# Token rows scattered whole to expert slots, plain reads of expert tiles, and final sums shared by TensorE and VectorE

### What does this kernel compute?

```python
# x: (64, 256, 192) f32; T = 64*64 tokens after pooling
h = pooled_window_attention(x)             # 12 heads, q max-pooled by 4
h = h + relative_attention(layernorm(h))   # 12 heads, 64 positions
...
t = rmsnorm(layernorm(h)) * scale          # T = 4096 tokens of 192
g = t @ gate_w.T + gate_b                  # 16 experts
vals, idx = top_k(g, 4); w = softmax(vals) / 4
hh = swiglu(einsum('th,ehf->tef', t, w1) + b1)      # 2 * 192 wide
y = einsum('tei,eih->teh', hh, w2) + b2
h = h + layernorm(h) + 4 * sum_over_chosen_experts(w * y)
```

### What was edited?

Each token's row is now written four times, once for each chosen expert, by POOL's indirect DMA: 196 floats, with its place and weight behind the 192 values. The slots' rows are blanked and given harmless places during the first stage, in 33 pieces of 1.6 MB. The table, the gather of rows and the separate write of rows are gone. SyncE reads a tile of 128 slots with two plain transfers at a register's address; ACT copies its place and weight. In the final sums PE and ACT handle the even pieces, DVE the odd ones, POOL none.

```diff
-BLOCKS = E * NT + NTILE
+BLANK = 16 * 128
+SLOTS = E * T + BLANK
+PIECES = SLOTS // BLANK
+DONE, PLACE, WEIGHT, ROW = D, D + 2, D + 3, D + 4
+KEEP = 7
...
+                def clear(n):
+                    sp.wait_ge(s_away, n + min(n, 1) + 2)
+                    sp.dma_start(slots[n * BLANK:(n + 1) * BLANK, :].rearrange("(p s) w -> p s w", p=128),
+                                 blank[:, n % 2, :, :]).then_inc(s_blank[n % 2], 16)
                 for n in range(1, NT):
                     load(n)
-                sp.dma_start(table, a["table"]).then_inc(s_table, 16)
-                sp.wait_ge(s_zero, 1)
-                sp.dma_start(rows[T:T + 1, :], zero[:, :]).then_inc(s_table, 16)
-                sp.wait_ge(s_table, 16 * 2)
+                    clear(n - 1)
+                for n in range(NT - 1, PIECES):
+                    clear(n)
...
+                def fill_blank(n):
+                    if not 0 <= n < PIECES:
+                        return
+                    if n == 0:
+                        pool.wait_ge(s_w, W_ALL)
+                    if n < 2:
+                        nc.gpsimd.memset(blank[:, n, :, :].rearrange("p s w -> p (s w)"), 0.0).then_inc(s_away, 1)
+                        pool.wait_ge(s_away, 2 * n + 1)
+                    wait(pool, s_blank[n % 2], 16 * (n // 2))
+                    nc.gpsimd.tensor_scalar(blank[:, n % 2, :, PLACE], away[:, :], 1.0, float(n * BLANK),
+                                            ALU.mult, ALU.add).then_inc(s_away, 1)
...
-                def keep_row(n):
-                    if not here(n):
-                        return
-                    sp.wait_ge(s_row, n + 1)
-                    dst = rows[0:T, :].rearrange("(p t) n -> p t n", t=NT)
-                    sp.dma_start(dst[:, n:n + 1, 0:D], row[:, n % 2, 0:D].unsqueeze(1)).then_inc(s_rw[n % 2], 16)
-                    sp.dma_start(dst[:, n:n + 1, D:256], row[:, n % 2, 128:D].unsqueeze(1)).then_inc(s_rw[n % 2], 16)
...
-                    wait(act, s_rw[n % 2], 32 * (n // 2))
-                    nc.scalar.activation(row[:, n % 2, 0:D], hs[:, n % 2, :], ACT.Identity,
+                    wait(act, s_tt, n - KEEP + 1)
+                    wait(act, s_sc[n % KEEP], 16 * TOPK * (n // KEEP))
+                    nc.scalar.activation(row[:, n % KEEP, :, 0:D],
+                                         hs[:, n % 2, :].unsqueeze(1).broadcast_to([128, TOPK, D]), ACT.Identity,
                                          scale=r2[:, n % 2, 1:2]).then_inc(s_row, 1)
...
-                    nc.scalar.activation(power4[:, n % 2, :], less[:, n % 2, :], ACT.Exp,
+                    wait(act, s_ginv, n - 1)
+                    nc.scalar.activation(lw.entry[:, n, :, 1], less[:, n % 2, :], ACT.Exp,
...
-                    nc.gpsimd.tensor_tensor(lw.entry[:, n, :, 1], power4[:, n % 2, :],
-                                            ginv[:, n % 2, :].broadcast_to([128, TOPK]), ALU.mult)\
+                    pool.wait_ge(s_row, n + 1)
+                    nc.gpsimd.tensor_tensor(row[:, n % KEEP, :, PLACE:ROW], lw.entry[:, n, :, :],
+                                            ginv[:, n % 2, :].unsqueeze(1).broadcast_to([128, TOPK, 2]), ALU.mult)\
...
-                    nc.gpsimd.indirect_dma_start(table[:, :], bass.IndirectOffsetOnAxis(sloti[:, n, j:j + 1], 0),
-                                                 lw.entry[:, n, j, :], None).then_inc(s_sc, 16)
+                    nc.gpsimd.indirect_dma_start(slots[:, :], bass.IndirectOffsetOnAxis(sloti[:, n, j:j + 1], 0),
+                                                 row[:, n % KEEP, j, :], None).then_inc(s_sc[n % KEEP], 16)
...
-                for n in range(RAW, E):
-                    sp.wait_ge(s_wl, 2 * (n - RAW + 1))
-                    ew.load(sp, n)
+                sp.wait_ge(s_base, 1)
+                first_slot = []
+                for k in range(NTILE):
+                    if k % 8 == 0:
+                        _, values = nc.values_load_multi_w_load_instructions(
+                            base[0:1, k:k + 8], engines=[mybir.EngineType.SP], min_val=0, max_val=SLOTS - 128,
+                            skip_runtime_bounds_check_because="128 times a block's number, which is a sum of counts "
+                            "of at most 32 blocks per expert, at least 0, and of the tile's number")
+                        first_slot = list(values)
+                    wait(sp, s_x, k - 3)
+                    wait(sp, s_kept, 2 * (k - 3))
+                    part = bass.ds(first_slot[k % 8], 128)
+                    sp.dma_start(x[:, k % 4, 0:D], slots[part, 0:D]).then_inc(s_in[k % 4], 16)
+                    sp.dma_start(x[:, k % 4, D:260], slots[part, 128:ROW]).then_inc(s_in[k % 4], 16)
+                    n = k - 1
+                    if RAW <= n < E:
+                        sp.wait_ge(s_wl, 2 * (n - RAW + 1))
+                        ew.load(sp, n)
...
-                for n, many in enumerate((128, REST)):
-                    last = nc.tensor.matmul(psA[0][0:many, 2 * n:2 * n + 2], begun[:, n * 128:n * 128 + many],
-                                            left[:, :], start=True, stop=True)
-                last.then_inc(s_begun, 1)
+                nc.tensor.matmul(psA[0][0:1, 0:NTILE], left[:, 0:1], begun[:, :], start=True, stop=True)\
...
-                pe.wait_ge(s_bin, 32)
-                for m, bank in enumerate((psX[1], psF[1])):
-                    for n, many in enumerate((128, REST)):
-                        last = nc.tensor.transpose(bank[:, n * 128:n * 128 + many], blocks[0:many, n, :, m],
-                                                   ident[0:many, 0:many])
-                    last.then_inc(s_bt, 1)
-                pe.wait_ge(s_weight, 1)
...
+                    nc.scalar.activation(target[:, bass.ds(k.n, 1)], x[:, k.ring, 258:259], ACT.Copy).then_inc(s_kept, 1)
+                    nc.scalar.activation(weight[:, bass.ds(k.n, 1)], x[:, k.ring, 259:260], ACT.Copy).then_inc(s_kept, 1)
...
-                nc.vector.tensor_tensor(block_of[:, 0:1], psA[0][:, 0:1], ew.order[:, 0:1], ALU.add)\
-                  .then_inc(s_block, 1)
-                nc.vector.tensor_tensor(block_of[0:REST, 1:2], psA[0][0:REST, 2:3], ew.order[0:REST, 1:2], ALU.add)\
-                  .then_inc(s_block, 1)
+                nc.vector.scalar_tensor_tensor(out=base[:, :], in0=psA[0][0:1, 0:NTILE], scalar=128.0, in1=ew.order[:, :],
+                                               op0=ALU.mult, op1=ALU.add).then_inc(s_base, 1)
...
-                nc.vector.tensor_copy(target[:, :], psX[1][:, 0:NTILE]).then_inc(s_target, 1)
-                dve.wait_ge(s_target, 1)
-                nc.vector.tensor_scalar(source[:, :], target[:, :], 2, None, ALU.arith_shift_right).then_inc(s_shift, 1)
-                dve.wait_ge(s_shift, 1)
-                nc.vector.tensor_scalar(source[:, :], source[:, :], T, None, ALU.min).then_inc(s_source, 1)
-                dve.wait_ge(s_bt, 2)
-                nc.vector.tensor_copy(weight[:, :], psF[1][:, 0:NTILE]).then_inc(s_weight, 1)
...
-                pool.wait_ge(s_block, 2)
-                view = table[:, :].rearrange("(b s) f -> b (s f)", s=128)
-                for n, many in enumerate((128, REST)):
-                    nc.gpsimd.indirect_dma_start(
-                        blocks[0:many, n, :, :].rearrange("p s f -> p (s f)"), None, view,
-                        bass.IndirectOffsetOnAxis(block_of[0:many, n:n + 1], 0)).then_inc(s_bin, 16)
-                pool.wait_ge(s_source, 1)
-                def gather(k):
-                    if not k.on():
-                        return
-                    wait(pool, s_x, k.n - 3)
-                    nc.gpsimd.indirect_dma_start(x[:, k.ring, :], None, rows[:, :],
-                                                 bass.IndirectOffsetOnAxis(source[:, k.n:k.n + 1], 0))\
-                      .then_inc(s_in[k.ring], 16)
                 def send(k):
                     if not k.on():
                         return
+                    pool.wait_ge(s_kept, 2 * k.n + 1)
                     pool.wait_ge(s_out, k.n + 1)
                     nc.gpsimd.indirect_dma_start(places[:, :], bass.IndirectOffsetOnAxis(target[:, k.n:k.n + 1], 0),
                                                  y[:, k.ring, :], None).then_inc(s_sent[k.ring], 16)
 
-                for n in range(-4, NTILE + 3):
-                    gather(Slot(n + 4))
-                    send(Slot(n - 3))
+                for n in range(NTILE):
...
+                    if n % 2 == 0:
+                        sp.wait_ge(s_ha, n + 2)
+                    else:
+                        sp.wait_ge(s_sum, TOPK * (n // 2 + 1))
...
-            @block.gpsimd
-            def _(pool):
-                for n in range(NC):
-                    pool.wait_ge(s_in[n], 16)
-                    nc.gpsimd.tensor_tensor(part[n][:, :, 2, :], part[n][:, :, 2, :], part[n][:, :, 3, :], ALU.add)\
```

(134 more changed lines are left out.)

5 lines of the change are left out of this document (1 added, 4 removed).

### Where does the old version spend its time?

The page is one execution under the profiler, slowest core; times in us unless marked ns, Lnnn a source line. Parts: engine busy times, 40 slices in busy tenths (PEclk is TensorE's granted clock), DMA queues, the critical chain, the costliest instruction groups (busy, mean ns, idle before and its releaser), DMA issues. The chain is left out here.

```text
span 1357.8 us, 32396 instructions
## 1 busy us (share of the span) xinstructions
PE 1146.6 (84%) x9358; PEld 948.1 (70%) x9359; DVE 1040.9 (77%) x3159; ACT 776.7 (57%) x2309; POOL 832.4 (61%) x1115
## 2 busy tenths in 40 slices
PE   6999999999999979999999974176888888888830
PEld 4778878788787768888888863165766777776720
DVE  4888888888888627788988973177787878878748
ACT  3777777777777647677767751155444444444410
POOL 2555555555555423778878886433777777777734
PEclk8999999999999979989999975556999999999965
DMA  3111111111112035657666660244222222222338
GB/s 92 33 48 33 48 33 40 40 32 48 33 47 78 1 107 147 121 122 142 130 140 129 128 117 13 62 157 134 83 85 84 82 87 83 86 85 84 84 141 354
DMA packets 150435, 122.03 MB, mean 90 GB/s; under 512 B 69861, under 2 KB 131911, under 8 KB 149272
## 3 DMA queue, kind: packets, MB, share of 16 engines
q1 hardware_dynamic: 131992, 87.02, 24.5%
q0 software_dynamic: 18320, 33.48, 8.3%
HBM read 73.58 MB, written 47.54 MB: 89 GB/s over the span
## 5 line engine op out<-in xcount | busy, mean ns | idle before, releaser
L1796 POOL DMA_INDIRECT expert_out<-e_y,e_target x144 | 147.1, 1021 | 84.9 <-ACT e_y L1649 58.9
L661 POOL TENSOR_SCALAR p_p<-p_p,p_inv 128x256 f32<-128x256 f32 x384 | 192.3, 518 | 0.0
L1788 POOL DMA_INDIRECT e_row<-token_rows,e_source x144 | 150.6, 1046 | 54.3 <-issue 31.6
L460 ACT ACTIVATE p_p<-p_psS,p_negmax 128x256 f32<-128x256 f32 x384 | 176.5, 472 | 8.7 <-DVE p_negmax L559 8.6
L1634 ACT ACTIVATE e_sig<-e_glu 128x192 f32<-128x192 f32 x144 | 52.3, 363 | 215.0 <-DVE e_glu L1729 204.4
L1566 PE MATMUL e_psF<-e_w,e_x_high 128*128 x432 | 144.1, 389 | 28.2 <-DVE e_x_low L1721 20.4
L1403 POOL DMA_INDIRECT slot_table<-l_entry,l_sloti x128 | 136.9, 1069 | 35.3 <-issue 34.1
L659 POOL TENSOR_TENSOR p_idle<-p_inv 128x1 f32<-128x1 f32 x64 | 12.4, 195 | 213.5 <-DVE p_inv L567 213.5
L559 DVE TENSOR_REDUCE p_negmax<-p_psS 128x2 f32<-128x512 f32 x192 | 122.9, 681 | 23.3 <-PE p_psS L365 23.2
L1566 PE MATMUL e_psY<-e_w,e_act_high 128*128 x432 | 106.0, 316 | 11.1 <-issue 5.9
L1566 PEld LDWEIGHTS e_psF<-e_w,e_x_high 128*128 128x128 f32 x432 | 75.8, 199 | 55.1 <-issue 54.8
(11 more groups left out here) (186 smaller groups left out, 3511.3 us busy)
## 6 DMA issues: line engine op xcount, KB each, us to landing
rel_scratch<-l_sq SPq DMA_DIRECT2D x64, 384.0 KB
l_bias<-rel_scratch SPq DMA_DIRECT2D x128, 96.0 KB
c_part<-expert_out SPq DMA_DIRECT2D x8, 1536.0 KB, 17.3
e_w_raw<-in_w SPq DMA_DIRECT2D x16, 576.0 KB, 3.9
p_x<-in_xT SPq DMA_DIRECT2D x32, 256.0 KB, 2.9
p_x<-in_xT SPq DMA_DIRECT2D x64, 128.0 KB, 3.1
token_rows<-l_row SPq DMA_DIRECT2D x32, 96.0 KB, 5.1
out<-hall SPq DMA_DIRECT2D x8, 384.0 KB, 7.0
```

Source lines behind the costliest of these rows:

```text
L460: last = nc.scalar.activation(p[:, b, j, :], psS[u][:, g, :], ACT.Exp, bias=negmax[:, b, j:j + 1], scale=1.0, accum_out=total[:, b, j:j + 1])
L661: last = nc.gpsimd.tensor_scalar(p[:, b, j, :], p[:, b, j, :], inv[:, b, j:j + 1], 1.0, ALU.mult, ALU.mult)
L1788: nc.gpsimd.indirect_dma_start(x[:, k.ring, :], None, rows[:, :], bass.IndirectOffsetOnAxis(source[:, k.n:k.n + 1], 0))\
L1796: nc.gpsimd.indirect_dma_start(places[:, :], bass.IndirectOffsetOnAxis(target[:, k.n:k.n + 1], 0), y[:, k.ring, :], None).then_inc(s_sent[ ...
```

### What were the times without the change?

| what | value |
|---|---|
| median of 3 runs (lowest, highest) | 1356.35 us (1349.37, 1357.01) |
| the profiled execution: its time, its span | 1359.58 us, 1357.8 us |
| PE, DVE, POOL, ACT busy | 84%, 77%, 61%, 57% |
| 0 to 480 us (pooled attention): PE busy, DMA share, granted clock | 458.2 us, 0.15, 0.98 |
| the same in 540 to 860 us (relative attention and gate) | 276.9 us, 0.55, 0.89 |
| the same in 860 to 925 us (plan, first tiles of experts) | 35.2 us, 0.45, 0.55 |
| the same in 925 to 1290 us (experts) | 309.8 us, 0.28, 0.97 |
| the same in 1290 to 1358 us (last tiles, final sums) | 11.9 us, 0.64, 0.59 |
| the same in 1320 to 1330 us (final sums) | 0 us, 1.01 (430 GB/s), 0.50 |
| one f32 product of 256 columns (p_psS), mean | 413 ns |
| POOL's gathers of e_row in 925 to 1290 us | 131, 1051 ns each |

### Did it help?

The edit saved 1.6% of the run time.

| | before | after |
|---|---|---|
| median, lowest and highest | 1355.67 us (1349.37 to 1357.01, 4 runs) | 1332.33 us (1329.82 to 1334.50, 4 runs) |
| span of the profiled execution | 1357.8 us | 1330.5 us |

The ratio is 0.9836, with a 95% interval of 0.9801 to 0.9872: the kernel is 1.6% faster. The forecast was 1349 us, between 1332 and 1369.

What follows compares the result with a forecast made beforehand. It took no one bound: engines waiting on each other in the plan, DVE, PE and ACT in the expert loop, DVE in the sums, loaded PE, POOL and DMA in attention. 1356 - 7 - 2 + 2 = 1349 us, 8 in 10 between 1332 and 1369.

Steps and rivals of the forecast that it cites:

- faster plan: Between attention and experts: a register load and plain read replace table reading, transposes, casts and gather; some 7 us go.
- faster final sums: Final sums: without POOL's additions the last piece costs 4 x 0.96 us after landing, ending at 1349.6; 2 us saved.
- slower relative attention: Local attention stage: PE, POOL and DMA are all loaded and scatters carry more bytes; 2 us charged.
- local attention would lose 2 us: Local attention: scatters carry 12.8 MB, 4 MB of row writes go, DVE already waits 29.1 us for l_bias; 2 us charged.
- ACT's row copy: Local attention: ACT's copy of a token's row grows by about 0.5 us a tile.
- The strongest way to the other side: Scatters nearly double the 29.1 us bias wait and PE stays at half clock in the sums: about 1385 us.
- expert loop: Experts: DVE and PE wait only for each other and for ACT; no gain from removing the gather.
- The gather: Expert loop: POOL is relieved of its gathers, which gains nothing, as DVE and PE do not wait for POOL.
- ACT's copies of place and weight: Expert loop: two new one-column copies a tile fit in ACT's 180.8 us of waiting for e_glu.
- The clock did rise soon enough: Final sums: if PE's clock rises from 0.50 to 1.00 after some 10 us, PE ends near 1350.
- The blanking: First 480 us: writing 53 MB of blank rows adds 0.26 to the DMA share of 0.15, hidden.

### Why was the prediction right in its direction and wrong in where the time went?

The prediction summed a faster plan (7 us), faster final sums (2 us) and a slower relative attention (2 us) to 1349 us, 7 us less than before. The kernel took 1332.33 us, 23.3 us less. That this lies inside the stated range of 1332 to 1369 us, 0.3 us above its lower end, is owed to the width of the range and not to the account: the largest gain was in a stage for which a loss was forecast. A gain of over 1% had been given a chance of 0.28, less than no change.

**The main cause: the 8-byte scattered writes.** In the kernel before, POOL scattered 16384 entries of 8 bytes during relative attention. In 560 to 780 us SyncE's packets took 29.2 ns each; with 784-byte rows scattered instead they took 24.4 ns. The bias tiles came sooner, DVE's waiting for them fell from 29.1 us to 6.5 us, and the stretch from the first to the last sum over the bias shrank from 307.0 to 289.8 us. When only the 8 bytes were scattered in the new kernel, to a table of 8-byte rows, with its ring of seven row buffers, its plan and its sums kept, the stretch was 306.9 us, the packets took 29.1 ns, and the kernel took 1351.03 us, where one with whole rows (and with the old row writes and ACT's old waits besides), measured in the same set of runs, took 1334.47. The bias tiles go through DRAM: they are written to it and read back once the write has landed. For that landing SyncE waited 32.5 us before, 3.0 us after, and 87.7 us with the 8-byte scatter in the new kernel, so a part of the delay was already in that write. The Trainium skill, in "DMA: Bandwidth & Descriptors", section Specifications, gives 512 bytes as the least size for line rate, with a read-modify-write below it; the runs agree that an 8-byte write costs more than its bytes, since with 0.10 MB scattered in 560 to 780 us the stretch was 17.1 us longer than with 9.25 MB. They do not show that a read-modify-write was the reason, nor whether it is the size alone or also that the small entries lay side by side in their table.

**The step that failed: local attention would lose 2 us.** Local attention is the stage of relative attention and gate. The prediction counted the bytes: 12.8 MB of scatters come, 4 MB of row writes go, so the bias reads would wait a little longer. This had the wrong sign. The stretch gained 17.2 us. Its tail, up to the plan, gained 4.3 (50.6 to 46.3 us), and took 49.2 us with the 8-byte scatter in the new kernel. The number of scattered elements was the same before and after, and their size rose from 8 to 784 bytes. The profile before hid the cost from a reader who takes each queue by itself, since the scatters' own queue was busy only 1.1% of the DMA time; it stood in the packets of the neighbouring queue. The row writes, which also went, cost nothing: with them put back the kernel took 1332.42 us, and with ACT's old waits (for buffers two tiles back) in addition 1334.47. ACT's row copy grew by 0.48 us a tile (0.45 to 0.93), as forecast. The strongest way to the other side that was named, scatters doubling the wait for the bias, came out the other way round.

**The plan: right in its mechanism, too small, and then given back.** 7 us were forecast to go between the plan's numbers and the first tile, as a register load and a plain read replace the reading of the table, the transposes and the gather. 10.0 us went: 13.3 us became 3.3. But the expert loop then took 9.9 us longer, and the prediction had said that it would not change. About 5 us of that is at its start. The weights of the third expert are asked for only behind the reads of tiles, 1.7 us after the first tile's transposition instead of 11.2 us before it, so ACT waits 4.73 us for them and DVE 6.17 us for ACT. From the plan's start (ACT's first rounding of weights) to the last rounding of weights by DVE it took 78.6 us after (841.1 to 919.7) and 83.7 before (862.2 to 945.9): of the 10 us only 5.1 are left there. What the old plan took had been used to load weights. This is read from the traces; no run asked for the weights earlier.

**The gather: rightly called worthless, but the loop was not left alone.** Halving POOL's busy time in the loop (259.46 to 127.28 us) gained nothing, as was said, since DVE and PE wait for each other and for ACT. For the same products the loop took 345 us instead of 340, and DVE's busy time rose from 272.22 to 277.14 us. One instruction, the second product of the gated values, went from a mean of 352 ns to 381, and carries 3.7 us over the 126 tiles of that window (29 ns each). Its timing against POOL's scatter has changed with the gathers gone. In 950 to 1240 us 48 of 106 took 0.41 or 0.42 us, and in each of these the scatter began 0.02 or 0.03 us behind the product; 57 took 0.35 us, and in 54 of those it began 0.09 us or more behind. Before, all 107 took 0.34 or 0.35 us, and during 102 of them no POOL instruction began. Whether the scatter's start is the reason was not tried and stays open. ACT's copies of place and weight, 207 and 205 ns, fitted into its idle time, as forecast: DVE's wait for ACT's rounded half of the gated values stayed at 53 us over some 106 tiles.

**The final sums: right in kind, undersized by a misread row.** The prediction took 1351.9 us for the end of DVE's last sum and set the new end at 1349.6, which gave 2 us. But that was the end of the seventh piece's sums. The eighth's ended at 1354.8 us, so the same reckoning would have given 5.2 us. (Of the 24 sums 8 took about 2.4 us, a third and not half.) Counted from the first read of a piece, DVE's last sum did end 5.2 us earlier, after 35.9 us instead of 41.1; but the last write of the output then ended 5.0 us behind it instead of 3.0. The new sums alone are worth 3.2 us by the traces and 5.2 us by medians (1337.64 us with the old ones, 1332.42 with the new ones). The clock did rise soon enough: PE had been idle for 12.87 us, and the granted clock was 0.50 at its first product at 1295.57 us and 1.00 from 1300 us on. The first four products took 4.63 us and the next four 2.74, so 0.69 us each, where 0.64 had been estimated. DVE's sums take 0.96 us each once POOL does not add, against 2.44 us for the slow ones. The Trainium skill, in "SBUF — State Buffer", section "SBUF: two separate sides", has a port pair that DVE with two SBUF inputs and a GpSimd operation that reads SBUF hold exclusively; the trace agrees, with 2.44 us for a sum beside a POOL addition and 0.96 without. Another 3.4 us came from a shorter wait between the last result scatter and the first read of a piece (9.1 to 5.7 us), which the prediction did not have, and whose cause is not shown.

**The blanking: right.** Filling the slots' rows with zeros beforehand was forecast to add 0.26 to the DMA share of the first 480 us and to cost nothing. The share went from 0.15 to 0.40, PE's busy time from 458.24 to 458.90 us, and the stretch before relative attention from 505.6 to 506.0 us.

Summed up, in us of the profiled executions: relative attention and its tail -21.5, plan -10.0, experts and their end +10.4, sums -6.6, first stage +0.4, which is the measured -27.3 between 1357.8 and 1330.5. The forecast of 1349 us had +2 for the first of these terms, -7 for the second, nothing for the third and -2 for the fourth. The third took back about as much as the second gave.

### What carries over to other kernels?

Count scattered writes by elements and by whether each is tiny, and not by bytes alone: here, carrying the payload in the scattered element was cheaper than scattering an index beside it, for a hundred times the bytes. Compare the time per packet of a queue that the change does not touch; that is where the cost showed here, and not in the small queue's own share. When a waiting phase is cut, look for the loads that were hidden under it; whether issuing them earlier would have kept the plan's 10 us was not tried here.

### What was not expected of the hardware?

- SyncE's packets took 20% longer (29.2 ns against 24.4) beside 8-byte scatters, whose own queue filled 1.1% of the DMA time, than beside 784-byte ones.
- The 8-byte scatters also go with a wider spread of times: the kernel before had 1345.21 to 1359.43 us in 15 runs on one chip and the new kernel with the 8-byte scatter 1346.35 to 1359.80 in 8, while four kernels with whole rows stayed within 5 us each (1329.82 to 1334.50, 1329.56 to 1333.92, 1332.46 to 1335.32, 1335.52 to 1339.36). Fewer runs were taken of the latter.
- A DVE product of 192 columns went from a mean of 352 ns to 381 while POOL had less to do: 48 of 106 took 0.41 or 0.42 us, each with a POOL scatter beginning 0.02 or 0.03 us behind it. The cause is open.
